# Two buffers for gathered rows and a reordered block boundary in an adapted gate/up/down layer

## The edit

The gathered rows get a second buffer (`ab0`, `ab1`), and the rounding of B_up for the next chunk moves behind this chunk's silu and act. Registers for token columns are loaded in quarters, two in each of the chunks 5 to 8 (counted from 0), instead of in halves in the chunks 7 to 10. The token sums move from the boundary into the last two chunks (in block 0 into the last one), and the last of them, T3, gets a buffer of its own. At the boundary A and x are rounded in pairs, one half of the block's tokens after the other, and the ranks wait for each half alone. `td` is kept in the last chunk's `act` buffer, and the products of B_down with `td` (`adapted`) run in the next block's first chunk. The transposition of the first chunk's A_down goes to another bank. The loads of the last layer's A and B weights move to the last block.

```diff
         s1_at = top["at"]
-        ra_raw = sb("ra_raw", [P, C, RS], F32)
-        ra_lo = sb("ra_lo", [P, C, RS], F32R, at=s1_at)
-        rb_raw = sb("rb_raw", [P, D], F32)
+        ab = [sb("ab1", [P, NGT, STAB], F32)]
...
-        ab = sb("ab", [P, NGT, STAB], F32)
+        apart = CONST_SORT + P
+        assert CONST_AT["ident"] == CONST_SORT and C * RS <= CONST_SORT and GT <= CONST_SORT
+        t_three = sb("t_three", [P, 2, apart], F32, at=const_at)[:, :, 0:GT]
+        four_at = (CONST_N - 2 * GT) // 8 * 8
+        t_four = sb("t_four", [P, 2, GT], F32, at=const_at + 4 * four_at)
+        assert apart + GT <= four_at
+        ab.insert(0, sb("ab0", [P, NGT, STAB], F32))
...
         td_at = top["at"]
-        td_hi, td_lo = pair("td", [P, TB])
-        snap = sb("snap", [P, SNAPS, GT], F32, at=td_at)
+        snap = sb("snap", [P, SNAPS, GT], F32)
...
-        T_SUM = (t_one, t_two, t_four, t_one)
+        T_SUM = (t_one[:], t_two[:], t_four[:], t_three)
...
-        def columns(eng, fc, t, taken, placed):
-
-            for k, part in enumerate(((0, 1), (2, 3))):
+        def columns(eng, fc, t, taken, placed, place):
+
+            for k in range(2):
+                if last(fc, 5 - k):
+                    placed.extend(block_cols(eng, t, (2 * k + place,)))
                 if last(fc, 3 - k) and t < NTB - 1:
-                    taken.extend(block_cols(eng, t + 1, part))
-                if last(fc, 1 - k):
-                    placed.extend(block_cols(eng, t, part))
+                    taken.extend(block_cols(eng, t + 1, (2 * k + place,)))
+
+        def td(t):
+
+            q = (NF * t + NF - 1) % 2
+            return act_hi[:, q, :], act_lo[:, q, :]
...
             def load_second():
 
-                sp.wait_ge(S["x1_f"], C * NTB)
-                sp.wait_ge(S["idx_tab_ready"], 4)
-                sp.wait_ge(S["mask1_ready"], 1)
+                sp.wait_ge(S["xt_lo_s"], 4 * (NTB - 1))
                 sp.dma_start(ra_raw[:], a["ra"]).then_inc(S["late_in"], 16)
...
+                        load_second()
 
                 chunks(sp, t, load, 1, 2)
 
             for t in range(1, NTB):
-                if t == 1:
-                    load_second()
                 body(t)
 
...
             def rows(n):
 
                 (t, fc), par = divmod(n, NF), n % 2
-                pool.wait_ge(S["bu_hi_s"], n)
-                pool.wait_ge(S["bu_lo_s"], n)
+                pool.wait_ge(S["bu_hi_s"], max(n - 1, 0))
+                pool.wait_ge(S["bu_lo_s"], max(n - 1, 0))
                 pool.wait_ge(S["ad_ps"], max(n - 1, 0))
                 for g in range(NGT):
-                    pool.indirect_dma_start(ab[:, g, :], None, a["ab"],
+                    pool.indirect_dma_start(ab[par][:, g, :], None, a["ab"],
                                             bass.IndirectOffsetOnAxis(idx_tab[:, NGT * t + g, fc:fc + 1], 0)
                                             ).then_inc(S[f"ab_in{par}"], 16)
                 pool.indirect_dma_start(ad_raw[:, par, :], None, a_rows,
...
-            high_at(0)
+            high_at(0, 0)
+            high_at(0, 1)
             high_bu(0, 0)
             high_first(1, taken)
+            high_plain(1, 1)
             high_tg(0, 0)
...
             def close(t, taken):
                 if t < NTB - 1:
-                    high_x1(t + 1, 0, taken[:GI])
-                    high_x1(t + 1, 1, taken[GI:])
-                    high_at(t + 1)
+                    for g in range(NGT):
+                        high_at(t + 1, g)
+                        high_x1(t + 1, g, taken[g * GI:(g + 1) * GI])
                     high_t(t + 1, (0, 1))
                 act.wait_ge(S["td_m"], t + 1)
-                high(td_hi[:], tm[:, 1, :], S["td_hi_s"])
-                high(td_lo[0:HALF], tm[0:HALF, 1, :], S["td_hi_s"])
+                act.wait_ge(S["dn_ps"], NF * (t + 1))
+                high(td(t)[0], tm[:, 1, :], S["td_hi_s"])
+                high(td(t)[1][0:HALF], tm[0:HALF, 1, :], S["td_hi_s"])
                 if t < NTB - 1:
                     high_t(t + 1, (2,))
                     high_tg(t + 1, 0)
-                    high_tg(t + 1, 1)
                     high_t(t + 1, (3,))
...
                 def step(fc, n, m, par):
-                    if not last(fc):
+                    first = isinstance(fc, int) and fc == 0
+                    if not first and not last(fc):
                         high_plain(n + 1, 1 - par)
-                    high_bu(1 - par, m + par)
-                    high_ad(n, par)
+                    high_ad(n, par, psT if first else psX)
                     high_dn(n, par)
                     if not last(fc):
                         high_sums(n + 1)
-                    columns(act, fc, t, taken, placed)
                     act.wait_ge(S["gate_ps"], n + 1)
                     act.wait_ge(S["act_f_s"], n)
                     act.activation(silu[:], psG[:], ACT.Silu).then_inc(S["silu_s"], 1)
                     act.wait_ge(S["act_f_s"], n + 1)
                     high(act_hi[:, par, :], act_f[:], S["act_hi_s"])
+                    if not first:
+                        high_bu(1 - par, m + par)
+                    columns(act, fc, t, taken, placed, 0)
+                    columns(act, fc, t, taken, placed, 1)
                     if last(fc, 3):
                         high_bd(t)
 
-                chunks(act, t, step, 1, 3)
+                chunks(act, t, step, 1, 5)
                 close(t, taken)
...
                     first = isinstance(fc, int) and fc == 0
                     u = UNITS_W * (n - NF)
 
-                    if first:
-                        high_ad(n, par)
+                    columns(act, fc, t, taken, placed, 0)
                     keep(0, psG, u + U_A11 + 1)
                     keep(1, psU, u + U_S1 + 1)
-                    high_dn(n, par)
-                    keep(2, psG, u + U_S2 + 1)
-                    if last(fc, 4) and t == 2:
-                        act.wait_ge(S["late_in"], 48)
+                    if first:
+                        keep(2, psG, u + 3)
+                        high_ad(n, par, psT)
+                        high_tg(t, 1)
+                        high_dn(n, par)
+                    else:
...
-            def late(fc, t, taken):
-                if t < NTB - 1:
-                    if last(fc, 1):
-                        sum_t(t + 1, 0, taken)
-                    if last(fc):
-                        sum_t(t + 1, 1, taken)
-                        sum_t(t + 1, 2, taken)
+            def late(fc, t):
                 if last(fc, 2):
                     dve.wait_ge(S["bd_hi_s"], 2 * t + 1)
                     low(bd_lo[0:HALF], fix_b[0:HALF], bd_hi[0:HALF], S["bd_lo_s"])
...
             def close(t, taken):
                 if t < NTB - 1:
-                    low_x1(t + 1, taken)
-                    low_at(t + 1)
+                    low_at(t + 1, 0)
+                    low_x1(t + 1, 0, taken)
+                    low_at(t + 1, 1)
+                    low_x1(t + 1, 1, taken)
                 dve.wait_ge(S["td_ps"], NF * (t + 1))
                 dve.wait_ge(S["tg_lo_s"], 2 * (t + 1))
                 masked(tm[:, 1, :], psT[:], slice(0, P), t, S["td_m"])
-                dve.wait_ge(S["td_hi_s"], 2 * t + 1)
-                low(td_lo[HALF:P], tm[0:HALF, 1, :], td_hi[0:HALF], S["td_lo_s"])
+                if t < NTB - 1:
+                    mask_tg(t + 1, 0)
+                    low_tg(t + 1, 0)
+                dve.wait_ge(S["td_m"], t + 1)
+                dve.wait_ge(S["td_hi_s"], 2 * t + 2)
+                low(td(t)[1][HALF:P], tm[0:HALF, 1, :], td(t)[0][0:HALF], S["td_lo_s"])
                 if t < NTB - 1:
                     dve.wait_ge(S["td_lo_s"], t + 1)
-                    dve.wait_ge(S["td_hi_s"], 2 * t + 2)
-                    open_tg(t + 1)
-                    sum_t(t + 1, 3, taken)
+                    mask_tg(t + 1, 1)
+                    low_tg(t + 1, 1)
...
                 def step(fc, n, m, par):
-                    low_ad(n, par)
+                    first = isinstance(fc, int) and fc == 0
+                    low_ad(n, par, psT if first else psX)
                     if not last(fc):
+                        if not first:
+                            low_plain(n + 1, 1 - par)
                         add_weights(n + 1)
-                        low_plain(n + 1, 1 - par)
+                    else:
+                        for k in (0, 3, 1, 2):
+                            sum_t(t + 1, k, taken)
                     low_dn(n, par)
                     if not last(fc):
                         low_sums(n + 1)
-                    low_bu(1 - par, n + 1)
-                    columns(dve, fc, t, taken, placed)
                     dve.wait_ge(S["silu_s"], n + 1)
                     dve.wait_ge(S["up_ps"], n + 1)
                     dve.wait_ge(S["act_lo_s"], n)
                     dve.tensor_tensor(act_f[:], psU[:], silu[:], ALU.mult).then_inc(S["act_f_s"], 1)
```

(104 more changed lines are left out.)

33 lines of the change are left out of this document (14 added, 19 removed).

## The computation

```python
x = x + _L0_ffn_ref(_L0_cond_ref(x, L0_cond_weight, itok_B_3_7), ...)
x = x + _L1_ffn_ref(_L1_cond_ref(x, ..., itok_B_2_6, 0), ...)

def _L1_cond_ref(x, W_gate, W_up, W_down, A_gate, B_gate, A_up, B_up, A_down, B_down, lora_indices, layer_idx):
    def lora_add(base, inp, A, B):
        Ab = A[layer_idx][lora_indices]          # (64, 16, 512): one adapter of rank 16 for each item
        Bb = B[layer_idx][lora_indices]
        t = jnp.einsum('bri,bni->bnr', Ab, inp)
        return base + jnp.einsum('bor,bnr->bno', Bb, t) * SCALE
    gate = lora_add(jnp.einsum('bnh,fh->bnf', x, W_gate), x, A_gate, B_gate)   # f = 1376
    up = lora_add(jnp.einsum('bnh,fh->bnf', x, W_up), x, A_up, B_up)
    act = jax.nn.silu(gate) * up
    return lora_add(jnp.einsum('bnf,hf->bnh', act, W_down), act, A_down, B_down)   # h
```

## Where the time went without the edit

| | us |
|---|---|
| median of three runs (782.17 to 789.21) | 782.24 |
| the profiled execution, its own time | 779.84 |
| its span | 778.0 |
| PE busy in the span | 694.3 (89%) |
| DVE busy | 442.2 (57%) |
| ACT busy | 330.4 (42%) |
| POOL busy | 212.6 (27%) |
| PE waits for ACT's silu, ten times | 25.2 |
| PE waits for DVE's low part of A, four times | 17.1 |

### One profiled run, no edit

One profiled execution on the slowest core, in us unless ns is written; L12 is line 12 of the kernel. 1 busy time (PEld: TensorE's weight loads), 2 busy tenths in 40 slices (PEclk: granted clock), 3 DMA queues, 4 the chain that ended last, 5 costly groups with the idle time before them and its releaser, 6 DMA issues.

```text
span 778.0 us, 12965 instructions
## 1 busy us (share of the span) xinstructions
PE 694.3 (89%) x3957; PEld 601.4 (77%) x3957; DVE 442.2 (57%) x1079; ACT 330.4 (42%) x758; POOL 212.6 (27%) x190
## 2 busy tenths in 40 slices
PE   5999999978778877779998869999967999999998
PEld 3887888866667666669998768998957899887776
DVE  5597876485354454654554565444464645545655
ACT  3675632354233342544445425444343445535221
POOL 1365102012312113424333433333351433300000
PEclk9999999999988989999999969999988999999999
DMA  8885531046757566738776807877743877710112
GB/s 308 316 329 198 191 107 51 1 159 225 277 172 262 202 213 236 274 135 303 275 271 237 284 1 262 292 272 255 248 176 98 312 285 281 257 49 1 55 55 108
DMA packets 42058, 156.28 MB, mean 201 GB/s; under 512 B 6256, under 2 KB 9648, under 8 KB 36240
## 3 DMA queue, kind: packets, MB, share of 16 engines
q1 hardware_dynamic: 31312, 124.37, 44.9%
q0 software_dynamic: 10320, 30.94, 10.9%
q10 hardware_dynamic: 368, 0.29, 0.2%
HBM read 125.43 MB, written 30.15 MB: 200 GB/s over the span
## 4 chain that ended last, share of the span: by engine, by line
PE 43%; DVE 9%; issue 4%; ACT 3%; DVEq 2%; DMA 1%; ACTq 0%; POOL 0%
PE psD L1727 5%; PE psD L1728 5%; PE psD L1729 5%; PE psX L1727 3%; PE psX L1728 3%; PE psX L1729 3%; PE psG L1727 3%; PE psG L1729 3%; PE psG L1728 3%; PE psU L1729 2%; PE psU L1727 2%; PE psU L1728 2%; DVEq L485 2%; DMA ab<-in_ab,idx_tab 1%; DVE xt_lo L1087 1%
## 5 line engine op out<-in xcount | busy, mean ns | idle before, releaser
L743 POOL DMA_INDIRECT ab<-in_ab,idx_tab x88 | 95.7, 1087 | 322.7 <-issue 315.0
L1727 PE MATMUL psD<-act_hi,dn_hi 128*128 128x512 f32 x176 | 72.0, 409 | 0.0
L1728 PE MATMUL psD<-act_lo,dn_hi 128*128 128x512 f32 x176 | 69.5, 395 | 0.0
L1729 PE MATMUL psD<-act_hi,dn_lo 128*128 128x512 f32 x176 | 69.3, 394 | 0.0
L884 ACT ACTIVATE snap<-psG 128x256 f32<-128x256 f32 x99 | 38.4, 388 | 65.3 <-PE psG L1729 55.1
L1727 PE MATMUL psG<-xt_hi,factors 128*128 128x256 f32 x198 | 57.6, 291 | 7.1 <-ACT snap L884 4.3
L1729 PE MATMUL psG<-xt_hi,factors 128*128 128x256 f32 x198 | 56.8, 287 | 0.0
L1728 PE MATMUL psG<-xt_lo,factors 128*128 128x256 f32 x198 | 56.8, 287 | 0.0
L1727 PE MATMUL psX<-xt_hi,factors 128*128 128x256 f32 x132 | 39.3, 298 | 12.5 <-DVE ad L1087 9.3
L773 ACT ACTIVATE bu<-ab 128x512 fp32r<-128x512 f32 x44 | 27.6, 627 | 52.3 <-DMA ab<-in_ab,idx_tab 52.3
L1087 DVE TENSOR_TENSOR ad<-psX,ad 128x128 fp32r<-128x128 f32 x44 | 12.8, 291 | 64.3 <-ACT ad L773 64.3
(11 more groups left out here) (405 smaller groups left out, 2184.2 us busy)
## 6 DMA issues: line engine op xcount, KB each, us to landing
factors<-factors SPq DMA_DIRECT2D x33, 1792.0 KB, 7.8
dn_raw<-in_dn SPq DMA_DIRECT2D x44, 256.0 KB, 2.8
cond_w_raw<-in_cond_w SPq DMA_DIRECT2D x8, 1024.0 KB, 10.8
gu_raw<-in_gu SPq DMA_DIRECT2D x11, 512.0 KB, 3.4
factors<-gu_plain SPq DMA_DIRECT2D x11, 512.0 KB, 3.3
factors<-gu_sum_hi SPq DMA_DIRECT2D x11, 512.0 KB, 4.4
factors<-gu_sum_lo SPq DMA_DIRECT2D x11, 512.0 KB, 5.7
x_all<-in_x_t SPq DMA_DIRECT2D x4, 1024.0 KB, 7.4
```

The source lines that it names most:

```text
L743: pool.indirect_dma_start(ab[:, g, :], None, a["ab"], bass.IndirectOffsetOnAxis(idx_tab[:, NGT * t + g, fc:fc + 1], 0)).then_inc(S[f"ab_in ...
L1727: pe.matmul(ps, wh, xh, start=start, stop=False, skip_group_check=True)
L1728: pe.matmul(ps, wh, xl, start=False, stop=False, skip_group_check=True)
L1729: return pe.matmul(ps, wl, xh, start=False, stop=stop, skip_group_check=True)
```

## On the chip

Faster: a run takes 7.1% less time than it did.

The kernel took 729.27 us (727.65 to 731.43, four runs), the kernel before 783.9 us (782.17 to 789.21, four runs, one more than in the table above); the ratio is 0.9294, with a 95% interval of 0.924 to 0.9349. The profiled execution has a span of 727.1 us, 50.9 us less than before.

A forecast was written before the change was run, and what follows sets the result against it. The prediction took a gather loop through one buffer to bound plain chunks and a serial chain the block boundaries. Gains of 23, 5, 16 and 2 us sum to 46 us, so 782 becomes 736 us, range 716 to 758 us.

The forecast's parts named there:

- Step 1: Plain block: the loop through the single gather buffer sets each chunk at 13.9 us; two buffers and later B_up rounding end that.
- Step 2: Plain block: TensorE's work, near 11.3 us, sets the chunk next; 23 us from ten chunks, 5 us more from the clock.
- Step 3: Three block boundaries: token sums leave the chain, ranks start on half of A and x; half the idle time, 16 us.
- Step 4: Register loads in the chain of waits, 16 us, mostly at boundaries counted already; 2 us more gained.
- The rival: Another wait holds plain chunks at 13.9 us, h's products run exposed, 13.6 us: 796 us; slower by over 1%, chance 0.03.

## Review

### Why the prediction was right, and which of its steps were not

Forecast were 736 us with a range of 716 to 758 us. Measured were 729.3 us, 54.6 us less than the 783.9 us of the kernel before (50.9 us between the two profiled executions). Two terms were too small, one was too large, and the reason given for that one was wrong. That the total came within 7 us is luck in part: the plain block gave 6.1 us less than counted, the boundaries 8.5 us and the late chunks 5.6 us more, and two losses of 1.4 and 2.3 us were not counted at all.

**The main cause.** In the kernel before, each plain chunk lasted as long as one turn of a loop: a gather of adapter rows of 5.7 us into the only buffer, the rounding on ScalarE, a gap of 6.3 us until VectorE had done its part of the rounding too and the buffer was free, and the issue of the next gather, 13.9 us in all. VectorE's part stood behind the weight sums; in the turn from 291.75 to 305.65 us it is this line of its timeline (start us, us, engine, line, operation):

```profile
302.96 0.69 DVE L1087 TENSOR_TENSOR bu<-ab,bu 64x512 fp32r<-64x512 f32 x1
```

The change broke this loop, and the ten chunks after the first took 116.2 instead of 138.0 us. The boundaries between blocks gave a little more, 24.5 us at three of them (91.6 to 67.1 us), and the late chunks of each block 7.6 us. With the second buffer and the new order of the roundings both taken out again, the kernel took 764.9 us, 35.6 us more, and ten plain chunks 144.4 us. This shows the loop to be the largest single cause. It is not 35.6 us of the gain: the ten chunks were then 6.3 us longer than in the kernel before, by the traces because the new order of other work had stayed, and 21.9 us is what the plain block gained.

**Step 1, the gather loop: right, with a part put in the wrong place.** The prediction said that the loop sets the plain chunk, and that two buffers together with the later rounding of B_up end that. Undoing both shows it. But in the plain block the second buffer is not needed: with one buffer and the new order ten chunks took 114.3 us, with two buffers and the old order 122.6 us. Where ScalarE's and VectorE's roundings follow each other, the buffer is free again soon enough. The second buffer earns its 13.5 us (742.8 us without it) at the boundaries. GpSimd's gather of the next block's A stands behind a gather of rows in the program. With one buffer that one has to wait a chunk longer for the buffer; at boundary 1 A's gather was issued at 292.3 us instead of 278.0 us, and TensorE waited 9.9 us for A, for which it does not wait with two buffers. The Trainium skill's page "PSUM — Partial Sum Buffer", section "Engine vs sequencer instructions", says that the queues of ScalarE, VectorE and GpSimd are strict FIFO. The trace agrees: although nothing that A's gather waits for was missing (the block before had long used its A), it was issued only behind the gathers of rows, and 0.30 us after the last of them.

**Step 2, what sets the chunk next: wrong.** The prediction said that TensorE's work of about 11.3 us would set the plain chunk, and counted 23 us, and 5 us more for the clock. (By its own figures, 13.9 less 11.3 us in ten chunks, it would have been 26 us; it gives no reason for 23 us. And 113.26 / 10.1 is 11.2.) The chunk came to 11.6 us, and the block gave 21.9 us. The number is near, the reason is not. TensorE's clock did rise, from 0.89 to 0.97, so its work fell to about 10.3 us a chunk (97.48 us in 110 us, which hold 9.5 chunks). It then waited again: 12.5 us of 110 were idle. Two loops took the place of the old one, both through the stores of the weight blocks to HBM, and in two of the chunks the register loads. One loop, 10.8 us, goes on through the load of W_down, which is issued behind the stores; the other, 11.2 us, through the wait of the next weight sums for the stores. With W_down's load issued ahead of the stores ScalarE's wait for the load, 39.5 us from 180 to 290 us, was gone, and one of 45.7 us for the weight sums stood there. The ten chunks took 112.9 us, 3.3 us less, and TensorE was still idle for 12.9 us of 110. The kernel took 729.7 us, no less; its profiled execution (730.7 us) had lost 5.1 us ahead of the plain block. So TensorE's work did not set the chunk, and the rise of its clock did not add to the gain as counted: of 28 us, 21.9 came. The Trainium skill's page "Perfetto Trace Analysis", section "Optimization Strategy", says that the same gap again and again on the engine that should be saturated can mean too little room for the next tile, and names the buffer count. The trace before agrees in the gap: from 180 to 290 us TensorE waited eight times for ScalarE's silu, 18.0 us in all. But more buffers were not the only way out, as one buffer with another order of the roundings made the ten chunks as short (114.3 us).

**Step 3, the boundaries: right in kind, too small.** The prediction counted half of TensorE's idle time there, 16 us. Measured were 24.5 us, less 1.4 us by which the chunks 0 to 5 of the blocks became longer. The token sums are most of it. With them put back behind the last chunks the kernel took 745.0 us, 15.8 us more, and the boundaries were 4.9, 4.5 and 6.3 us longer. Loading the registers in halves at their old places made the boundaries 4.1 us longer in all. Boundary 1 gave only 4.0 us where the other two gave 10. What is left, the rounding in pairs and the products that run ahead of the masked ranks, was read from the chains alone: at boundary 2 the ranks took 4.6 us before (451.5 to 456.1 us, at half clock) and 1.7 us after (417.6 to 419.3 us, only their second half in the chain). No run took these two out.

**Step 4, the register loads: too small.** The prediction gave them 2 us beyond the boundaries. The late chunks alone gave 7.6 us, and with the loads in halves again, at their old places, the kernel took 743.8 us, 14.6 us more, of which 9.9 us lay in the late chunks and 4.1 us at the boundaries. The prediction's mistake was to take them for a part of the boundary. They stood between one chunk's act and the next chunk's first sums; in one chunk of block 1 with the loads in halves, a half took VectorE's sequencer 2.9 us, 2.3 us of them with VectorE idle. In blocks 1 and 2 of the kernel before, the last three chunks so took 11.4, 9.9 and 10.0 us, and 12.9, 9.9 and 10.0 us, against 9.3 to 9.6 us after the change. In block 3, which loads half as many, the late chunks gained 0.1 us.

**What the prediction did not see.** From the last act to the end the kernel lost 2.3 us. `td` now lies in the buffer of the last chunk's act, so its rounding has to wait for the last down product; ScalarE waited 4.4 us for that product. The first product with `td` started 7.8 us after the last act instead of 6.6 us, which is half of the loss. It is read from the traces and was not tried by itself; the other half stays open.

**The rival.** The forecast named as the other side that some other wait holds the plain chunk at 13.9 us and that h's products run exposed. Such a wait was there, through the very stores that it named, but at 11 us and not at 13.9 us. The products stood in the first chunk of each block at the cost of 0.5 us in the chunk that follows (9.5 instead of 9.0 us), 1.5 us in three blocks and not 13.6 us. The 13.6 us had been counted from the 283 ns of a matmul's record, but these records overlap: in the chain of boundary 1 these matmuls follow each other at 0.12 us.

The losses of the kernels with one part taken out add up to 66 us (35.6, 15.8 and 14.6), more than the whole gain. They were each measured with the other parts in place, and where several waits of like length lie beside each other, the parts cannot simply be added.

### What to carry to other kernels

When a loop through one buffer sets the period, measure the next longest loop before the engine's busy time is taken for the new period: here TensorE had 10.3 us of work in a chunk of 11.6 us. A shorter hold on the only buffer can be worth as much as a second one: here the two roundings that free it were put next to each other. The queue that issues into the buffer may profit most, since whatever stands behind the blocked transfer waits too. Loads of registers count as instructions of the engine whose sequencer does them, and they belong where that engine waits anyway.

### What the runs showed of the hardware that was not expected

- For four registers VectorE's sequencer took 0.34 us (median) for the load itself, in the plain block of the changed kernel up to 1.05 us, and about 0.2 us more for each register. Eight took 2.9 us (398.4 to 401.3 us with the loads in halves), and VectorE was idle for 2.3 us of them, from the end of the instruction before.
- TensorE's granted clock in the plain block was 0.89 with 26.7 us idle of 140, and 0.97 after the change with 12.5 us idle of 110. Idle time alone does not tell it: with two buffers and the old order of the roundings the same 12.5 us of 110 went with 0.92, with one buffer and the new order 8.6 us of 110 with 0.95.
- At boundary 1 of the changed kernel TensorE waited for 1.5 and 2.0 us, until 308.5 us. After that the matmuls of 256 columns follow each other at 0.21 us from 309.1 to 313.8 us (granted clock 0.50, that is 1.2 GHz), and at 0.12 us from 313.9 us on (1.00, 2.4 GHz). The page's busy time for the same 3957 matmuls of the whole run fell by 18.6 us.
